# VectorE's register loads in batches of 5, 5, 8 and 6, and the tile ids ahead of slot block 3

### Which function is being tuned?

```python
xn = layernorm(x)
# s: attention over channels, 8 heads of 16
y = xn * rsqrt(mean(xn * xn) + 1e-6) * norm_weight
q, k, v = split(y @ w_qkv.T)            # (batch, head, 16, tokens)
q, k = l2norm(q) * exp(temperature), l2norm(k)
s = (softmax(q @ k.T) @ v) @ w_out.T    # the softmax is 16 x 16 per head
# g: each token goes to its best expert of 8
p = softmax(xn @ Wr); e = argmax(p)
g = silu(max(p) * (gelu(xn @ W1[e] + b1[e]) @ W2[e] + b2[e]))
out = x + s * g
```

### Which lines change?

VectorE's 24 values were loaded in three batches of eight, all in the softmax: before the norms' Newton step, before the similarities are scaled, and after their minima. Now a batch of five stands in each of the first two places, and none in the third. Eight follow after the normalising of tile 3, and six after the split of tile 1, both in the first turns of the loop. Apart from that, the tile number is computed ahead of slot block 0, and `in_tile` and `tagged` each move ahead by one slot block.

```diff
--- before.py
+++ after.py
@@ -68,6 +68,7 @@
 WARM_ROWS = 14
 WARM_P1 = 8
 LOAD = 8
+SHORT = 5
 W1_FIRST = 2
 
 
@@ -535,18 +536,18 @@
                 v.tensor_tensor(in_slot[:, g], slot[:, g * GJ:(g + 1) * GJ].unsqueeze(1).to_broadcast([P, P, GJ]),
                                 slot_iota[:], ALU.is_equal).then_inc(in_slot_ready, 1)
 
-            slots_of(0)
             after(base_at)
             with nc.allow_low_precision(reason="a whole number from 0 to 22, and fp16 holds it"):
                 base_at = mark(v.tensor_tensor(tile[:], over_i[:], start[:], ALU.add))
-            slots_of(1)
+            slots_of(0)
             after(base_at)
             base_at = mark(v.tensor_tensor(in_tile[:], tile[:].unsqueeze(1).to_broadcast([P, NT, NJ]), tile_iota[:],
                                            ALU.is_equal))
-            slots_of(2)
+            slots_of(1)
             after(base_at)
             v.tensor_tensor(tagged[:], in_tile[:], id1[:].unsqueeze(1).to_broadcast([P, NT, NJ]), ALU.mult
                             ).then_inc(in_tile_ready, 1)
+            slots_of(2)
             slots_of(3)
 
             et_at = mark(v.tensor_tensor(et[:], base[:, 1:E].unsqueeze(1).to_broadcast([P, NT, E - 1]),
@@ -559,9 +560,9 @@
                                                   op0=ALU.mult, op1=ALU.mult, accum_out=n2[:, i, b:b + 1])
                 return last
 
-            def more_offsets(first):
-
-                return offsets(mybir.EngineType.DVE, e128_at, (E - 1) * P, first, first + LOAD)
+            def more_offsets(first, stop):
+
+                return offsets(mybir.EngineType.DVE, e128_at, (E - 1) * P, first, stop)
 
             dve.wait_ge(slots_done, 1)
             v.tensor_scalar(from_row[:], slots_ps, -1.0, 0.0, ALU.add, ALU.max).then_inc(from_ready, 1)
@@ -582,7 +583,7 @@
             link(norms(1))
             v.tensor_scalar(n2[:], n2[:], NORM_FLOOR * NORM_FLOOR, None, ALU.max).then_inc(n2_ready, 1)
             dve.wait_ge(tables_ready, 1)
-            used, *b_off = more_offsets(0)
+            used, *b_off = more_offsets(0, SHORT)
             dve.wait_ge(n2_ready, 1)
             dve.wait_ge(nroot_ready, 1)
             link(v.scalar_tensor_tensor(out=nt_[:], in0=ni[:], scalar=-0.5, in1=ni[:], op0=ALU.mult, op1=ALU.mult))
@@ -594,7 +595,7 @@
             last.then_inc(simT_ready, 1)
             dve.wait_ge(etemp_ready, 1)
             link(v.tensor_scalar(qscale[:], ni[:, 0, :], etemp[:, 0:1], -1.0, ALU.mult, ALU.mult))
-            b_off += more_offsets(LOAD)
+            b_off += more_offsets(SHORT, 2 * SHORT)
             dve.wait_ge(sim_done, 1)
             sim_at = []
             for b in range(NB):
@@ -603,8 +604,6 @@
             for b in range(NB):
                 after(sim_at[b])
                 v.tensor_reduce(smin[:, b:b + 1], sim[:, b, :], AX_X, ALU.min).then_inc(sim_ready, 1)
-            b_off += more_offsets(2 * LOAD)
-
             def weights():
 
                 dve.wait_ge(prob_ready, 1)
@@ -706,10 +705,12 @@
             split_xT(0)
             keep_xT(2)
             normalise(3)
+            b_off += more_offsets(2 * SHORT, 2 * SHORT + LOAD)
             dve.wait_ge(mat_done, 1)
             link(v.tensor_copy(mat_hi[:], mat_ps))
             v.tensor_tensor(mat_lo[:], mat_ps, mat_hi[:], ALU.subtract).then_inc(mat_split, 1)
             split_xT(1)
+            b_off += more_offsets(2 * SHORT + LOAD, NT + 1)
             dve.wait_ge(b2_in, 16)
             ffn_out(0, 0)
             keep_xT(3)
```

### Where does the old version spend its time?

How to read it: one execution, slowest core, us unless ns; L and a number is a source line. 1 busy time by engine, 2 the same in 40 slices (tenths; PEclk the granted TensorE clock), 3 DMA queues, 4 the chain that set the end, 5 groups by cost and what they waited for, 6 DMA issues and landing times.

```text
span 76.8 us, 2198 instructions
## 1 busy us (share of the span) xinstructions
PE 64.9 (85%) x590; PEld 60.6 (79%) x590; DVE 57.9 (75%) x265; ACT 50.2 (65%) x158; POOL 47.1 (61%) x68
## 2 busy tenths in 40 slices
PE   4997885969849999999999999999999999977000
PEld 4974455959529899999899999999999999966000
DVE  0178866997565887688999989889989984888830
ACT  0635629920405972899799999999999957894200
POOL 6970508900677777777778687777878432544550
PEclk9999999999999999999999999999999999999975
DMA  0999999389793786778358647655456111011110
GB/s 1 264 306 271 288 298 290 104 360 302 206 302 79 294 223 183 160 192 205 117 175 210 182 80 189 181 176 180 146 190 175 36 34 39 6 34 34 41 36 1
DMA packets 8414, 12.65 MB, mean 165 GB/s; under 512 B 1296, under 2 KB 3987, under 8 KB 8401
## 3 DMA queue, kind: packets, MB, share of 16 engines
q1 hardware_dynamic: 5984, 9.59, 42.4%
q0 software_dynamic: 1216, 2.38, 11.7%
q10 hardware_dynamic: 1200, 0.53, 2.5%
HBM read 10.32 MB, written 2.36 MB: 165 GB/s over the span
## 4 chain that ended last, share of the span: by engine, by line
POOL 37%; issue 29%; DMA 20%; PE 4%; DVE 3%; ACTq 1%; POOLq 1%; ACT 1%; SPq 0%; DVEq 0%
POOL out_dram L400 21%; POOL xg L392 16%; DMA xe<-in_L_attn_x_dram 8%; DMA xg<-token_rows,from_row 6%; DMA token_rows<-xe 6%; PE bank L889 1%; PE bank L918 1%; PE bank L874 1%; ACT xT L740 1%; POOL xr L380 1%; ACTq L728 1%; ACTq L725 1%; PE bank L882 1%; POOLq L400 0%; SPq L305 0%
## 5 line engine op out<-in xcount | busy, mean ns | idle before, releaser
L400 POOL DMA_INDIRECT out_dram<-xg,to_row x19 | 19.1, 1004 | 12.0 <-DVE xg L670 9.2
L791 ACT ACTIVATE gs<-bank,b1t 128x128 f32<-128x128 f32 x76 | 23.1, 366 | 3.5 <-PE bank L1027 2.9
L392 POOL DMA_INDIRECT xg<-token_rows,from_row x19 | 18.4, 969 | 9.9 <-issue 5.2
L1009 PE MATMUL bank<-xTs,w1r 128*128 128x128 f32 x152 | 20.3, 277 | 0.1
L1027 PE MATMUL bank<-w2s,gs 128*128 x152 | 20.0, 275 | 0.0
L1009 PEld LDWEIGHTS bank<-xTs,w1r 128*128 128x128 f32 x152 | 18.5, 192 | 0.5 <-issue 0.3
L1027 PEld LDWEIGHTS bank<-w2s,gs 128*128 128x128 f32 x152 | 18.5, 191 | 0.0
L776 ACT ACTIVATE xns<-xg 128x128 f32<-128x128 f32 x15 | 7.5, 500 | 4.5 <-DMA xg<-token_rows,from_row 3.1
L800 ACT ACTIVATE th<-zs,xg 128x128 f32<-128x128 f32 x19 | 7.7, 404 | 2.9 <-DVE zs L648 2.9
L642 DVE SCALAR_TENSOR_TENSOR sg<-bank,xg,sg 128x128 f32<-128x128 f32 x19 | 6.5, 345 | 1.4 <-ACT sg L782 1.4
L1018 PE MATMUL bank<-mat_hi,xT_hi 128*128 128x256 f32 x19 | 6.9, 365 | 0.6 <-DVE sg L642 0.6
(11 more groups left out here) (153 smaller groups left out, 103.9 us busy)
## 6 DMA issues: line engine op xcount, KB each, us to landing
w1r<-in_L_ffn_W_dram SPq DMA_DIRECT2D x19, 256.0 KB
token_rows<-xe SPq DMA_DIRECT2D x2, 544.0 KB, 3.8
xe<-in_L_attn_x_dram SPq DMA_DIRECT2D x2, 256.0 KB, 3.6
xe<-in_L_attn_x_dram ACTq DMA_DIRECT2D x2, 256.0 KB, 4.8
b2s<-in_L_ffn_b_dram SPq DMA_DIRECT2D x1, 512.0 KB, 6.0
xg<-token_rows,from_row POOLq DMA_INDIRECT x19
out_dram<-xg,to_row POOLq DMA_INDIRECT x19, 2.4
wqkv<-in_L_attn_w_qkv_dram SPq DMA_DIRECT2D x1, 192.0 KB
```

The costliest lines, as they stand in the source:

```text
L392: gather = g.indirect_dma_start(xg[:, k, :], None, rows, At(ap=from_row[:, k:k + 1], axis=0))
L400: scatter = g.indirect_dma_start(out_v, At(ap=to_row[:, k:k + 1], axis=0), xg[:, k, 0:P], None, bounds_check=T - 1, oob_is_err=False)
L791: last = a.activation(gs[odd][:, c * P:(c + 1) * P], hT_ps[odd][:, c * P:(c + 1) * P], ACT.Gelu, bias=b1t[:, c, k:k + 1])
L1009: last = t.matmul(hT_ps[odd][:, c * P:(c + 1) * P], w1r[k % RING][:, c * P:(c + 1) * P], xTs[k % XT_RING][:], start=True, stop=True)
```

### How long did it take before?

| | |
|---|---|
| time, median of 3 runs | 78.7 us (78.52 to 80.28) |
| profiled execution, its own time | 78.74 us |
| its span | 76.8 us |
| busy: TensorE, VectorE, ScalarE, GpSimd | 64.9, 57.9, 50.2, 47.1 us |
| granted TensorE clock, mean | 0.981 |

### What did the forecast say?

From 24.5 us on TensorE's turns were taken to set the time, before that the route to the first turn. 78.7 less 0.1 gained plus 0.3 delay gave 78.9 us, between 78.2 and 79.6.

### Did it help?

New time over old: 1.0505, so slower.

| | before | after |
|---|---|---|
| time, median | 79.49 us (78.52 to 82.25, 4 runs) | 82.84 us (82.03 to 85.3, 4 runs) |
| ratio to before, 95% interval | | 1.0505 [1.0335, 1.0674] |
| span of the profiled execution | 76.8 us | 80.4 us |

The change makes the kernel 5% slower; "within 2%" was forecast, 78.9 us. The two profiled spans differ by 3.6 us.

The account below looks back on a forecast made before the run.

Parts of the forecast that it names:

- A register load costs about 0.09 us a value: Softmax on VectorE: idle times of 0.72 and 0.68 us, each with eight register loads in the way, price one load.
- Five instead of eight save 0.27 us twice: Softmax on VectorE: two shorter batches, the third gone, would bring the minima 0.5 us sooner than 24.12.
- The exponential waits for the gathered rows, not for the minima: Softmax on ScalarE: tile 0's normalising waits for rows landed at 23.82; the exponential follows at 24.22, behind the first half's minima.
- A gain of about 0.1 us ahead of tile 0: Before the first turn: TensorE transposes tile 0 a little sooner, so the copy at 24.80 may move up 0.1 us.
- The fourteen moved values cost about 1.3 us, against 0.7 us of room and with part of them hidden: 0.3 us of delay: Loop, between normalising and copy of tile 3: loads partly pass behind running instructions, so TensorE sees 0.3 us.
- As TensorE is busy to the end of the loop, a delay stays: Loop on TensorE: the 0.3 us of delay is not regained before the loop ends.
- The strongest way to a slower end is 80.0 us, with the whole 1.3 us reaching TensorE: Loop: all moved loads delay TensorE and nothing is gained in front, 80.0 us; slower by over 2% had chance 0.05.

### Why was the prediction wrong?

The kernel became slower by a factor of 1.0505 [1.0335, 1.0674], where 78.9 us and no change beyond 2% were forecast. The main cause is that three of VectorE's four new batches of register loads start off a multiple of four values in the table. Two of these stand in the loop, take 1.86 and 1.40 us in place of some 0.6 us each, and keep TensorE waiting 2.08 us for the copy of tile 3. That is 2.25 of the 3.6 us by which the profiled span grew. With batches of 4, 4, 8 and 8 in the very same places, which start at multiples of four, the loop's two loads took 0.60 us each, and the kernel was not told apart from the one before (ratio 1.0156 [0.9976, 1.0337]).

Point by point, each step of the prediction in short:

- *A register load costs about 0.09 us a value.* This is the step that failed. The price was the idle time ahead of two instructions divided by eight, as if a batch cost so much a value wherever it begins. A batch is one instruction in the trace. Eight values cost 0.60 us when it starts at a multiple of four and 1.85 us when it doesn't; with the kernel before's own batches of eight read from a table that begins five values into its tile, each took 1.25 us longer and the kernel 83.63 us in its one run. The loads had records of their own, 0.60 to 0.61 us for the later two batches of the kernel before, and only the idle time was read. One of the two idle times, 0.68 us ahead of the copy of tile 0, was not even the loads': the batch was done at 24.4 us, and the copy waited for TensorE until 24.76.
- *Five instead of eight save 0.27 us twice.* They saved nothing. Five values from a multiple of four took 0.60 us, like eight, and the second five, which starts at value 5, took 1.21 us in place of 0.61. The minima came at 24.57 us and not 0.5 us before 24.12.
- *The exponential waits for the gathered rows, not for the minima.* True of the kernel before. After the change the rows landed at 22.90 us in place of 23.82, and the exponential did wait, 1.02 us, for the minima. This cost nothing here: VectorE had the softmax's weights done at 26.47 us and TensorE came to use them at 27.59, after its product of tile 0. The sooner landing is not shown to be the change's: a second trace of the kernel before had it at 22.98 us, a second one of the change at 23.45.
- *A gain of about 0.1 us ahead of tile 0.* TensorE started the products of the similarities 0.13 us sooner, which is less than the traces differ among themselves, and the product of tile 0 0.60 us later, as its clock was lower by then.
- *The fourteen moved values cost about 1.3 us, against 0.7 us of room and with part of them hidden: 0.3 us of delay.* The mechanism was right and the term mis-sized. The moved loads took 3.26 us and the delay between the products of tiles 2 and 3 was 2.25 us, so that 1.0 us was hidden. With sixteen values moved, in two eights that start at multiples of four, they took 1.20 us, and the delay was 0.14 us (2.03 against 1.89 us between the products).
- *As TensorE is busy to the end of the loop, a delay stays.* It did: 3.58 us late at tile 3, 3.6 us at the end of the span.
- *The strongest way to a slower end is 80.0 us, with the whole 1.3 us reaching TensorE.* The way was the right one, the size again that of the loads. The second part of the loss, by the clock, was not among the ways named.

The rest of the span's loss, 1.34 us, lies ahead of tile 2, and TensorE waits for no other engine in it. From its products of the similarities to its product of tile 1 with W1 it took 5.94 us after the change and 4.47 us before. In that stretch TensorE's granted clock was 0.50, the lower of its two levels, from 24 to 27 us, and 1.00 in the kernel before. With the tile ids alone moved and the loads as they were, the clock fell too and the same way took 5.94 us; in a second trace of the change it took 5.90. In two more traces with the kernel before's loads and order it took 4.47 us, at a clock of 1.00. So this part comes without slow loads. From the trace with the tile ids alone moved to that of the change, with the clock down in both, the way from the similarities to tile 3 grew by 2.24 us, which is the loads' part once more.

Why the clock fell stays open. Just ahead of the products of the similarities TensorE had stood idle for 1.01 to 1.08 us in all six of these traces, the three in which the clock fell behind them and the three in which it stayed. The three with the fall are those with the tile ids moved. It fell as well, and for 6 us, behind 0.92 us of idle time with batches of 4, 4, 8 and 8 and the ids moved, and behind 2.42 us with the table that begins five values into its tile and the ids in their old places. But of fourteen runs of the kernel before on two chips eight had a mean clock of 0.954 to 0.959, no higher than the 0.959 of the trace with the tile ids alone moved, so that it probably has such falls as well; no trace of it shows one. The time with the tile ids alone moved, a ratio of 1.0125 [0.9835, 1.0415], does not settle it either.

### What carries over to other kernels?

Read register loads by their own records, not as idle time divided by values, and cut a table into batches that begin at multiples of four values: here four values from such a start cost 0.35 us, five or eight 0.60 us, and a batch from another start some 0.12 us and 0.22 us a value. Before loads move to a place behind which another engine waits, compare that engine's room (here 0.7 us ahead of the product of tile 3) with the batches as they will be cut there. Smaller batches can cost more than larger ones, as they shift the start of those behind them: five from value 5 took 1.21 us, where eight from value 8 had taken 0.61. Before a difference between two traces is put down to a change, compare the granted clock, stretch by stretch.

### What did the runs show of the hardware?

- A register load of several values from the table, which lies in SBUF, costs by its start, counted from the table's beginning. Four or eight bytes past a multiple of 16: 1.19 to 1.21 us for five values, 1.40 for six, 1.84 to 1.87 for eight, so 217 ns for each further value. On such a multiple: 0.60 us for five or eight, 0.35 to 0.36 for four. Two values that start 8 bytes past one took 0.53 us. A single value took 0.32 us on it and 0.31 past it.
- VectorE's first load took longer by some 0.24 us than later loads of the same size: 849 against 602 and 610 ns for eight values, 595 against 360 ns for four.
- The Trainium skill, in "DMA: Bandwidth & Descriptors", "Latency and other measured facts", gives a `tensor_load` a floor of about 600 ns. The eights from a multiple of four agree with that (596 to 637 ns behind the first); the four at 349 and the single values at 305 and 317 ns lie below it, and the measurement decides.
- The Trainium skill, in "Runtime: NRT & Kernel Launch", "Instruction fetch mechanics", puts a `TENSOR_LOAD`, which on this page reads HBM, at some 200 ns a register even in bulk. From the table in SBUF the runs here show such a price (217 ns) only for batches that start past a multiple of 16 bytes; eight values from such a multiple took 0.60 us, or 75 ns each.
- The same work of TensorE, from the products of the similarities to the product of tile 1, took 4.47 us in three traces at a granted clock of 1.00, and 5.90 to 5.94 us in three in which the clock was 0.50 for some 3 us of it.
